# TensorE's fp32r groups and ScalarE's copies take another order in the loop of a pre-LayerNorm block

### Which function is being tuned?

```
x = x + attn(layernorm(x))      # q,k,v = x@W + b; scores = q k^T / 8; out = (scores v) @ Wo + bo
x = x + ffn(layernorm(x))
def ffn(x):                     # fq: in blocks of 16, scale = max|x|/6, values rounded to the fp4 grid
    gate, up = fq(x) @ fq(w_gate).T, fq(x) @ fq(w_up).T          # 352 features
    return fq(silu(gate) * up) @ fq(w_down).T
```

### What does the change do?

In ScalarE's step the second GB copy goes ahead of the square of h, silu of the first half goes ahead of the third copy, and the third and fourth copies both stand ahead of the second LayerNorm's application. In TensorE's step all four `gb` groups and both `gate_up` halves come first, and `m_sum` 0, 1 and 2 follow them. VectorE's order is the same as before.

```
@@ ScalarE, step
                 if have(U):
                     xz_high_part(U)
+                if have(i):
+                    gb_copy(i, 1)
                 if have(V):
                     h_square(V)
-                if have(i):
-                    gb_copy(i, 1)
                 if isinstance(i, int) and i == 2:
                     ffn_copies()
+                if have(U):
+                    silu_of(U, 0)
                 if have(i):
                     gb_copy(i, 2)
+                    gb_copy(i, 3)
                 if have(X):
                     after(act, s_sh2, X)
-                if have(U):
-                    silu_of(U, 0)
-                if have(X):
                     ln_apply(lambda t: seq(X, t * D, D), lambda t: xn[:, t * D:(t + 1) * D], rstd2, shift2, s_xn)
-                if have(i):
-                    gb_copy(i, 3)
@@ TensorE, step
                 if isinstance(i, int) and i == 2:
                     ffn_transposes()
+                if have(U):
+                    gate_up(U, 0)
+                if have(i):
+                    gb(i, 2)
+                    gb(i, 3)
+                if have(U):
+                    gate_up(U, 1)
                 if have(i):
                     m_sum(i, 0)
-                    gb(i, 2)
-                if have(U):
-                    gate_up(U, 0)
-                if have(i):
                     m_sum(i, 1)
-                    gb(i, 3)
-                if have(U):
-                    gate_up(U, 1)
-                if have(i):
                     m_sum(i, 2)
                 if have(V):
                     h_transposes(V)
```

More of the change, by code:

```diff
@@ L924, in step @@
                     ffn_transposes()
-                if have(i):
-                    m_sum(i, 0)
-                    gb(i, 2)
                 if have(U):
@@ L930, in step @@
                 if have(i):
-                    m_sum(i, 1)
+                    gb(i, 2)
                     gb(i, 3)
@@ L935, in step @@
                 if have(i):
+                    m_sum(i, 0)
+                    m_sum(i, 1)
                     m_sum(i, 2)
```

### What did one profiled run look like?

How to read it: one execution, slowest core, us unless ns; L and a number is a source line. 1 busy time by engine, 2 the same in 40 slices (tenths; PEclk the granted TensorE clock), 3 DMA queues, 4 the chain that set the end, 5 groups by cost and what they waited for, 6 DMA issues and landing times.

```text
span 409.0 us, 9190 instructions
## 1 busy us (share of the span) xinstructions
PE 393.0 (96%) x2818; PEld 364.1 (89%) x2818; DVE 355.8 (87%) x969; ACT 242.2 (59%) x569; POOL 115.3 (28%) x271
## 2 busy tenths in 40 slices
PE   4999999999999999999999999999999999999856
PEld 3888899999999999999999999999999999999745
DVE  6477898989898889998988998989888999898996
ACT  4656665666556656665565566655655666556342
POOL 4034122333332223333322233333222333331100
PEclk9999999999999999999999999999999999999998
DMA  8940000000000000000000000000000000000000
GB/s 222 315 136 0 2 2 14 15 13 13 13 13 13 5 8 13 13 13 13 13 13 12 1 13 13 13 13 13 13 13 0 13 13 13 13 13 14 14 15 26
DMA packets 11358, 11.19 MB, mean 27 GB/s; under 512 B 761, under 2 KB 10962, under 8 KB 11346
## 3 DMA queue, kind: packets, MB, share of 16 engines
q1 hardware_dynamic: 11346, 11.04, 9.0%
HBM read 6.84 MB, written 4.19 MB: 27 GB/s over the span
## 4 chain that ended last, share of the span: by engine, by line
PE 89%; DVE 5%; POOL 1%; DMA 1%; ACT 1%; issue 1%; SPq 0%; POOLq 0%
PE ps_m L842 27%; PE ps_h L892 9%; PE ps_gb L828 7%; PE ps_gb L831 7%; PE ps_gb L827 7%; PE ps_h L884 5%; PE ps_x L777 3%; PE ps_m L811 3%; PE ps_up L875 2%; PE ps_up L872 2%; PE ps_gate L872 2%; PE ps_up L871 2%; PE ps_gate L875 2%; PE ps_gate L871 2%; PE ps_x L852 2%; PE ps_x L775 2%
## 5 line engine op out<-in xcount | busy, mean ns | idle before, releaser
L370 ACT COPY GB<-ps_gb 128x512 f32<-128x512 f32 x128 | 75.1, 587 | 102.1 <-PE ps_gb L831 101.7
L842 PE MATMUL ps_m<-GB,A_T 128*128 128x128 f32 x1024 | 135.3, 276 | 0.1
L842 PEld LDWEIGHTS ps_m<-GB,A_T 128*128 128x128 f32 x1024 | 127.5, 191 | 7.0 <-ACT GB L370 5.4
L295 POOL TENSOR_TENSOR var<-mv,eps 128x2 f32<-128x2 f32 x64 | 28.0, 438 | 262.5 <-DVE mv L462 262.5
L827 PE MATMUL ps_gb<-B_hi,G_hi 128*128 128x512 f32 x128 | 61.0, 477 | 0.0
L831 PE MATMUL ps_gb<-B_hi,G_lo 128*128 128x512 f32 x128 | 50.9, 398 | 0.0
L828 PE MATMUL ps_gb<-B_lo,G_hi 128*128 128x512 f32 x128 | 50.9, 397 | 0.0
L892 PE MATMUL ps_h<-wd_T,hz_T 128*128 128x128 f32 x372 | 48.1, 280 | 1.2 <-ACT hz_T L388 1.2
L892 PEld LDWEIGHTS ps_h<-wd_T,hz_T 128*128 128x128 f32 x372 | 45.2, 196 | 1.7 <-ACT hz_T L388 1.7
L298 POOL TENSOR_TENSOR rstd<-var,half 128x2 f32<-128x2 f32 x64 | 44.6, 697 | 5.0
L544 DVE TENSOR_TENSOR h<-ps_up,silu 128x352 f32<-128x352 f32 x62 | 32.5, 524 | 15.0 <-ACT silu L404 14.3
(11 more groups left out here) (149 smaller groups left out, 765.6 us busy)
## 6 DMA issues: line engine op xcount, KB each, us to landing
out_dram<-x_all SPq DMA_DIRECT2D x31, 128.0 KB, 1.7
x_all<-in_L_attn_x_dram SPq DMA_DIRECT2D x1, 3840.0 KB, 16.4
wq_in<-in_L_attn_Wq_dram SPq DMA_DIRECT2D x1, 512.0 KB, 3.7
wk_in<-in_L_attn_Wk_dram SPq DMA_DIRECT2D x1, 512.0 KB, 4.7
wv_in<-in_L_attn_Wv_dram SPq DMA_DIRECT2D x1, 512.0 KB, 6.9
wo_in<-in_L_attn_Wo_dram SPq DMA_DIRECT2D x2, 256.0 KB, 7.7
x_all<-in_L_attn_x_dram SPq DMA_DIRECT2D x2, 128.0 KB, 5.8
ffn_in<-in_L_ffn_w_down_dram SPq DMA_DIRECT2D x1, 176.0 KB, 6.8
```

The costliest lines, as they stand in the source:

```text
L370: nc.scalar.copy(GB[:, c, :], ps_gb[c % 2][:, :]).then_inc(s_gbs, 1)
L842: mm = nc.tensor.matmul(ps_m[:, M_], A_T[:, 4 * c + k, :], GB[:, c, k * D:(k + 1) * D], start=first, stop=last)
```

### How long did it take before?

| | |
|---|---|
| median time | 413.38 us |
| the profiled execution: span of its instructions | 409.0 us, beside the median time of 413.38 us |
| busy: TensorE matmul | 393.0 us (96% of the span) |
| busy: TensorE weight load | 364.1 us (89%) |
| busy: VectorE | 355.8 us (87%) |
| busy: ScalarE | 242.2 us (59%) |
| busy: GpSimd | 115.3 us (28%) |
| chain of waits | TensorE 89%, VectorE 5% |
| granted TensorE clock | 9 tenths or more in 39 of 40 slices |

### What was predicted before the run?

TensorE was taken to bound the kernel, busy for 96% of the span. A step growing by about 1.45 us, in 29 full steps, adds 42 us to 413.4 us, other waits little: 456 us predicted, range 445 to 467 us.

### Did it help?

The edit cost 11.4% of the run time.

The changed kernel takes 459.98 us, the median of 4 runs (459.09 to 460.55), beside 413.51 us for the kernel before, now the median of 4 runs (412.51 to 414.1). The ratio is 1.1136, with a 95% interval of 1.1099 to 1.1173: slower by 46.5 us.

The account below looks back on a forecast made before the run.

Parts of the forecast that it names:

- TensorE is the bound: Whole kernel: TensorE is busy for 96% of the span, so any idle time the new order adds is paid in full.
- The product comes late: VectorE's list: hu waits for the square, then ending near 201.75, not 201.06; the product ends near 204.07 instead of 203.66.
- The second half starts about 0.2 us sooner: TensorE's step: with a short release, the second gate/up half starts near 204.2 instead of 204.40.
- TensorE idles well over 1 us ahead of the second half: TensorE's step: waiting for VectorE's first product of h leaves it idle well over 1 us before the second gate/up half.
- 1.6 to 1.75 us of m_sum work follows it: TensorE's step: m_sum 0 and 1, moved behind the second gate/up half, take 1.6 to 1.75 us there.
- Small new waits add little that this wait doesn't cover: Step 2 and small new waits for xz_hi and the later copies add little beyond the second half's wait.
- each switch between fp32 and fp32r taken out might save 0.08 us: TensorE's step: two switches fewer at about 0.08 us each would give 408.6 us if the half needn't wait.

### Why was the prediction right, and where its sum was small?

The main cause: the second gate/up half may start only when VectorE has multiplied silu(gate) with up for the first half, and the new order moved 1.78 us of matmuls (m_sum 0 and 1) from the time before that wait to the time behind it, while the product of h itself came 0.36 us later (3.49 us behind the second group's last matmul, where it was 3.13), so that the half could start only 0.33 us sooner. With those sums put back ahead of the half the kernel took 426.3 us instead of 460.0.

- *TensorE is the bound, so idle time in its list is paid in full.* Right. With the square of h alone put back ahead of the second copy, TensorE waited 13.8 us less for the product, and the kernel took 446.2 us, 13.7 us less.
- *The product comes late because hu and hq (the quantisation of an earlier sequence's h) go first in VectorE's list, and hu needs ScalarE's square, now behind a copy.* Right as to mechanism. Predicted to be 3.54 us behind the second group's last matmul (203.54 - 200.00), it was 3.49 us (226.50 - 223.01). With TensorE's new order and ScalarE's old one, where the square stays early, silu stood behind the third copy instead, and the kernel took 464.9 us. So ScalarE's new order wasn't to blame; it saved some 5 us.
- *The second half starts about 0.2 us sooner.* It was 0.33 us: the product had ended 0.74 us ahead of the half, it now ends 0.05 us ahead of it, and it comes 0.36 us later.
- *TensorE idles well over 1 us ahead of the second half.* It was 1.02 us, barely over 1, since another 0.43 us of idle time fell earlier in the step, in and ahead of the first half. Together they are the 1.45 us by which the moved 1.78 us exceed the 0.33 us.
- *1.6 to 1.75 us of m_sum work follows it.* This is the term that was too small. The m_sum that the prediction read took 0.80 us because an fp32r group followed it; among fp32 work one takes 0.89 us (24 instructions in 2.68 us), so two are 1.78 us. The first matmul of the half, after idling, took a further 0.10 us (0.26 us to the next one, where it is 0.16). So a step grew by 1.56 us and not by 1.45, and 29 steps by 45.2 us and not by 42. Two misses in part cancel here, since the half's 0.33 us were taken as 0.2. The measured 459.98 us lies 4 us above the predicted 456; the 1.3 us of the loss outside the 29 steps weren't traced.
- *Small new waits add little that this wait doesn't cover.* Right, and worth a note: the first half came too early for its own operands, 0.43 us in a step, and cost nothing as long as the later wait was longer. With the later wait filled it showed up as 13 us (426.3 us), and with the first half moved back behind the third group that was gone too (412.5 us).
- *On the other side, each switch between fp32 and fp32r taken out might save 0.08 us.* It saves nothing that can be measured. With m_sum 0 and 1 back ahead of the second half and the first half behind the third group, both waits are gone, and each step has one switch from fp32 to fp32r and one back fewer than the kernel before; this took 412.53 us beside 412.43, ratio 1.0 (0.9973 to 1.0027). The longer first matmul of a group is offset by the shorter m_sum ahead of it: m_sum and group took 0.80 + 0.78 us with switches between them, in the kernel before, and 0.89 + 0.70 us without, in the changed one.

### What carries over to other kernels?

Before work is moved from ahead of a wait to behind it, compare two numbers: how long that work is, and how much sooner the wait can end without it. The second is the time by which the awaited result is ready too early today, less what the change delays that result. Here 1.78 us of sums were moved, against 0.74 us by which the product was early and 0.36 us by which it then came later; the step of a bound engine grows by about the difference, however tidy the new grouping is. A cost of switching read from one instruction's duration should be checked on the sum over the pair, since a neighbour may be shorter by as much. And when one wait has been taken out, look at what the moved work now holds up: with the product of h ahead of hu (a pass of the quantisation of the h before it) in VectorE's list, a wait that had cost nothing before (silu of the second half behind another LayerNorm's shift) took 12 us (440.1 us with it, 427.9 without).

### What did the runs show of the hardware that was not expected?

The clock held in the loop in spite of an idle stretch of about 1 us in every 13.2 us: 1.00 was granted in the changed kernel's step. In the last 30 us, where the loop is over and TensorE waits more, it fell. By windows of the kernel whose VectorE does the first product of h ahead of hu (440.1 us) (window, length, busy us of TensorE, its weight loads, VectorE, ScalarE, GpSimd, granted clock):

```profile
410.00:415.00 5.00, 3.93 (x28) 3.24 (x27) 3.83 (x13) 1.39 (x4) 0.93 (x3) 1.00 0.07 24
415.00:420.00 5.00, 2.59 (x14) 1.99 (x12) 4.55 (x10) 1.91 (x5) 0.30 (x2) 0.83 0.01 2
420.00:425.00 5.00, 3.88 (x17) 3.42 (x17) 3.67 (x10) 1.75 (x4) 0.00 (x0) 0.50 0.02 5
```

Ahead of the fall TensorE had idled 2.41 us for hz. The 12 matmul instructions of a down product, timeline of the same kernel, at the 2.4 GHz level and then at the 1.2 GHz level:

```profile
411.31 1.50 PE L893 MATMUL ps_h<-wd_T,hz_T 128*128 128x128 f32 x12
...
420.66 2.93 PE L893 MATMUL ps_h<-wd_T,hz_T 128*128 128x128 f32 x12 [0.57 <-ACT hz_T L388]
```

So one down product took 1.43 us longer. The Trainium skill, "TensorE: Matmul & The Clock Gate", section "What's actually happening", describes these two levels, set by how busy the engine has been of late; the rows agree on the levels. No length of idle time can be named for the fall: in the kernel before, the last down product took 2.92 us, in the changed kernel 1.60 us, each with the same 1.48 us of waiting for hz ahead of its transposes. All of this lies behind the loop, so it has no part in the growth of the step, but single runs differ along with it: the four of the kernel with the product first took 438.61 and 439.01 us at a mean granted clock of 1.0 and 0.996, and 441.2 and 441.48 us at 0.987 and 0.983.
